# A segment sum in two levels with 32-column matmuls, and gathers four groups ahead

### Which function is being tuned?

```python
h = layernorm(x)
msg = h[src]                                     # 100000 gathered rows
agg = segment_sum(msg, dst, num_segments=n)      # the part that is changed
deg = segment_sum(ones, dst, num_segments=n)
x = x + h @ W_self + (agg / max(deg, 1)) @ W_neigh + b
xn = layernorm(x) * gamma + beta
w = softmax of the top 2 of (xn @ Wr + br)       # per node
x = x + sum over e of w[e] * (gelu(xn @ W1[e] + b1[e]) @ W2[e] + b2[e])
```

### What was edited?

Each tile's matmul now has only 32 columns of weights. Every tile has its own base, the destination of its first edge; its one-hot is 32 wide (`SPAN`), and the four tiles of a group write the four quarters of the partitions of one bank. ScalarE copies that bank to SBUF (`copy_partial`). A second matmul (`move`), with one full one-hot for the group, sums and moves the 128 rows to their nodes in the block window. VectorE adds the moved sum, two slots after the group instead of one, and directly behind the biased rows of its slot instead of at the slot's end. A gather of group t waits until group t-4 is summed. A finished block's steps start a slot later, the dense units are planned closer together early (1.1 for 1.25 slots), and the claims that guard the merges are counted in another way. The set-up computes the bases of tiles and groups by a few small products, and checks that every tile spans under 32 nodes.

```diff
-ROWS_AHEAD = 2
+ROWS_AHEAD = 4
+NODE_HOTS = 6
+SPAN = P // GT
...
-DENSE_GAP = (1.25, 2.3)
+DENSE_GAP = (1.1, 2.3)
...
-            first = max(done_at[n] + 2, AHEAD + ...
+            first = max(done_at[n] + 3, AHEAD + ...
...
+            def copy_partial(t):
+                act.wait_ge(summed, t + 1)
+                if t >= 2:
+                    act.wait_ge(moved, t - 1)
+                act.copy(partial[t % 2], partial_b[:, 0:D + 1]).then_inc(copied, 1)
...
             for t in range(END):
+                if RAW - 1 <= t <= NG:
+                    copy_partial(t - 1)
                 for n in blocks_in(t, "copy"):
                     copy_sums(main, n)
...
             def group(t):
...
-                if t >= 2:
-                    pe.wait_ge(added, t - 1)
+                if t >= 1:
+                    pe.wait_ge(copied, t)
                 for i in range(GT):
-                    last = pe.matmul(bank[t % 2][:, 0:D + 1], onehot[:, q, i, :], group_row(t, i),
-                                     start=(i == 0), stop=(i == GT - 1))
+                    last = pe.matmul(partial_b[i * SPAN:(i + 1) * SPAN, 0:D + 1], tile_hot[q][:, i, :], group_row(t, i),
+                                     start=True, stop=True)
                 last.then_inc(summed, 1)
+
+            def move(t):
+                pe.wait_ge(copied, t + 1)
+                if t >= 1:
+                    pe.wait_ge(added, t)
+                pe.matmul(moved_b[:, 0:D + 1], node_hot[t % NODE_HOTS], partial[t % 2], start=True, stop=True).then_inc(moved, 1)
...
                     results(main, j)
+                if 1 <= t < NG:
+                    move(t - 1)
                 if t < NG:
                     group(t)
...
             def one_hots(t):
...
-                dve.tensor_tensor(onehot[:, q, :, :], iota[:, :].unsqueeze(1).broadcast_to([P, GT, P]),
-                                  target[:, g * GT:(g + 1) * GT].unsqueeze(2).broadcast_to([P, GT, P]),
-                                  ALU.is_equal).then_inc(hot_ready, 1)
+                dve.tensor_tensor(tile_hot[q], iota[:, 0:SPAN].unsqueeze(1).broadcast_to([P, GT, SPAN]),
+                                  target[:, g * GT:(g + 1) * GT].unsqueeze(2).broadcast_to([P, GT, SPAN]), ALU.is_equal)
+                if t >= NODE_HOTS:
+                    dve.wait_ge(moved, t - NODE_HOTS + 1)
+                dve.tensor_scalar(node_hot[t % NODE_HOTS], iota[:, :], place[:, g:g + 1], None, ALU.is_equal).then_inc(hot_ready, 1)
...
             def add_sums(t, blk):
-                dve.wait_ge(summed, t + 1)
+                dve.wait_ge(moved, t + 1)
...
-                    last = dve.scalar_tensor_tensor(out=a, in0=bank[t % 2][:, 0:D + 1], scalar=mask[:, g:g + 1],
+                    last = dve.scalar_tensor_tensor(out=a, in0=moved_b[:, 0:D + 1], scalar=mask[:, g:g + 1],
...
             def group_sums(t):
...
-                add_sums(t - 1, window_of.pop(t - 1))
+                hold(main.normal, len([n for n in range(NB) if block_at["normal"][n] <= t]))
+                add_sums(t - 2, window_of.pop(t - 2))
...
                     hidden_bias(main, main.unit(j), of_tile[j])
+                if 2 <= t < NG:
+                    group_sums(t)
...
-                if 1 <= t < NG:
-                    group_sums(t)
```

More of the change, by code:

```diff
@@ L86, in plan @@
         else:
-            first = max(done_at[n] + 2, AHEAD + math.ceil(FINISH_GAP[0] * min(n, FIRST_LIST + LIST_STEP) + FINISH_GAP[1] * max(n - FIRST_LIST - LIST_STEP, 0)), block_at["turn"][-1] + 3 if n else 0)
+            first = max(done_at[n] + 3, AHEAD + math.ceil(FINISH_GAP[0] * min(n, FIRST_LIST + LIST_STEP) + FINISH_GAP[1] * max(n - FIRST_LIST - LIST_STEP, 0)), block_at["turn"][-1] + 3 if n else 0)
         if n >= late:
@@ L133, in plan @@
     claimed = [(lists[[n for n, _ in lists].index(n)][1], upto) for n, upto in MERGE_CLAIMS]
-    for tiles, upto in (*claimed, (lists[-1][1] - NE, LAST_CLAIM), (lists[-1][1], NB - 3)):
+    for tiles, upto in (*claimed, (lists[-1][1] - UNCLAIMED, LAST_CLAIM), (lists[-1][1], NB - 3)):
         at = max(at, tile_at["add"][tiles - 1] + 4)
@@ L137, in plan @@
             if m not in DENSE_BLOCKS:
-                merges.append((m, tiles, at if tiles < lists[-1][1] - NE and at < NG else None))
+                merges.append((m, tiles, at if tiles <= lists[-2][1] and at < NG else None))
                 at += 2
@@ L211, in build @@
         onehot_flat = onehot[:, :, :, :].rearrange("p a b c -> p (a b c)")
+        tile_hot = [onehot_flat[:, q * P:(q + 1) * P].rearrange("p (i m) -> p i m", i=GT) for q in range(GS)]
+        node_hot = [onehot_flat[:, (GS + q) * P:(GS + q + 1) * P] for q in range(NODE_HOTS)]
+        moving = (GS + NODE_HOTS) * P
+        partial = [onehot_flat[:, moving + s * (D + 1):moving + (s + 1) * (D + 1)] for s in range(2)]
         sums_again = onehot_flat[:, GT * P:GT * P + D]
@@ L243, in build @@
         in_first = sb("in_first", [P, NG])
-        base_f = in_first[0:1, :]
         in_second = sb("in_second", [P, NG])
+        place_i = in_second[:, :].bitcast(I32)
+        place = onehot_flat[:, moving + 2 * (D + 1):moving + 2 * (D + 1) + NG]
+        in_span = sb("in_span", [P, 1])
+        reached = sb("reached", [P, 4])
+        tile_base = target[0:1, :]
         n_missed = sb("n_missed", [P, 2])
@@ L323, in build @@
         trash_out = sem("trash_out")
-        base_ready, base_bc, miss_sum, miss_bc, miss_ready = (
-            sem(n) for n in ("base_ready", "base_bc", "miss_sum", "miss_bc", "miss_ready"))
+        base_ready, ramp_products, miss_sum, miss_ready = (
+            sem(n) for n in ("base_ready", "ramp_products", "miss_sum", "miss_ready"))
         chain = sem("chain")
         gathered = [sem(f"gathered{q}") for q in range(GS)]
-        hot_ready, summed, added = (sem(n) for n in ("hot_ready", "summed", "added"))
+        hot_ready, summed, copied, moved, added = (sem(n) for n in ("hot_ready", "summed", "copied", "moved", "added"))
         m_idx, m_gathered, m_hot, m_sum, m_add, edges_done = (
@@ L345, in ring_of @@
                     return [sem(f"{name}_{n}{s}") for s in range(depth if planned else 1)]
-                self.sums_set = one("sums_set")
+                self.sums_set = None if planned else one("sums_set")
                 self.sums_turned = one("sums_turned")
@@ L461, in slots_at, with added_in, sums_by @@
             return slots_of[:, NB - 1 - n, :] if S.planned else slot_1[:, :]
+        def added_in(t):
+            return min(t + 2, NG)
+        def sums_by(t):
+            return sum(added_in(u) <= t for u in range(NG))
         def dense_in(t):
@@ L705, in take_rows @@
                 if k >= STAGE_BUFFERS:
-                    pool.wait_ge(summed, NG)
+                    pool.wait_ge(moved, NG)
                 else:
@@ L812, in _ @@
             raw_root_of(3)
[L813 to L817, removed]
+            for t in range(RAW - 2):
+                raw_normal(t + 2)
+                copy_partial(t)
+                if t + 4 < RAW:
+                    raw_root_of(t + 4)
             def copy_sums(S, n):
@@ L947, in _ @@
             pe.wait_ge(base_ready, 1)
-            pe.matmul(product_b[:, 0:NG], ones[0:1, :], base_f, start=True, stop=True).then_inc(base_bc, 1)
+            pe.matmul(product_b[:, 0:NT // 2], ones[0:1, :], tile_base[:, 0:NT // 2], start=True, stop=True)
+            pe.matmul(sums_b[:, 0:NT // 2], ones[0:1, :], tile_base[:, NT // 2:NT], start=True, stop=True)
+            of_group = tile_base.rearrange("o (g i) -> o g i", i=GT)
+            for i in range(GT):
+                last = pe.matmul(hidden_b[i * SPAN:(i + 1) * SPAN, 0:NG], ones[0:1, 0:SPAN], of_group[:, :, i], start=True, stop=True)
+            last.then_inc(ramp_products, 1)
             pe.wait_ge(ring_ones, 1 + 2 * (RAW - GS))
@@ L977, in turn_sums @@
                 if S.planned:
-                    pe.wait_ge(added, max(done_at[n] + 1, block_at["turn"][n] - 1))
+                    assert sums_by(block_at["turn"][n] - 1) > done_at[n]
+                    pe.wait_ge(added, sums_by(block_at["turn"][n] - 1))
                     turn(sums_b[:, 0:D], agg[:, b, 0:D])
@@ L1106, in _ @@
             for t in range(END):
+                if t == NG:
+                    move(NG - 1)
                 for n in blocks_in(t, "turn"):
@@ L1143, in _ @@
                     pe.wait_ge(miss_sum, 1)
-                    pe.matmul(small_b[0:1, 0:1], n_missed[:, 0:1], ones[:, 0:1], start=True, stop=True).then_inc(miss_bc, 1)
+                    pe.matmul(small_b[0:1, 2 * D - 1:2 * D], n_missed[:, 0:1], ones[:, 0:1], start=True, stop=True).then_inc(ramp_products, 1)
             pe.wait_ge(miss_ready, 1)
@@ new lines, in one_hots @@
+                if t >= NODE_HOTS:
+                    dve.wait_ge(moved, t - NODE_HOTS + 1)
+                dve.tensor_scalar(node_hot[t % NODE_HOTS], iota[:, :], place[:, g:g + 1], None, ALU.is_equal).then_inc(hot_ready, 1)
```

(52 more changed lines are left out.)

40 lines of the change are left out of this document (16 added, 24 removed).

### What does the profiler show before the change?

One profiled execution on the slowest core, in us unless ns is written; L12 is line 12 of the kernel. 1 busy time (PEld: TensorE's weight loads), 2 busy tenths in 40 slices (PEclk: granted clock), 3 DMA queues, 4 the chain that ended last, 5 costly groups with the idle time before them and its releaser, 6 DMA issues.

```text
span 1371.5 us, 22195 instructions
## 1 busy us (share of the span) xinstructions
PE 1122.6 (82%) x6356; PEld 990.3 (72%) x6357; DVE 861.0 (63%) x2801; ACT 427.6 (31%) x804; POOL 948.0 (69%) x1027
## 2 busy tenths in 40 slices
PE   0357888987996788999888888788798898989977
PEld 0246777887885687898777677677687786877867
DVE  6765565657576475776667567576476765655537
ACT  5612232323242233344233334232333331311221
POOL 5746575767676677676676677677777777777774
PEclk9888999999998899999999999999899999999999
DMA  9778797875545447566654655564577677766766
GB/s 332 254 247 258 241 286 235 266 251 173 181 151 182 141 141 233 180 228 193 192 183 147 197 174 179 177 186 141 187 229 244 211 230 211 247 217 222 226 194 220
DMA packets 174489, 287.57 MB, mean 210 GB/s; under 512 B 25632, under 2 KB 105888, under 8 KB 174240
## 3 DMA queue, kind: packets, MB, share of 16 engines
q1 hardware_dynamic: 123232, 153.76, 34.3%
q0 software_dynamic: 45696, 124.88, 30.2%
q10 hardware_dynamic: 5440, 7.47, 1.6%
HBM read 228.81 MB, written 57.20 MB: 209 GB/s over the span
## 4 chain that ended last, share of the span: by engine, by line
PE 67%; DVE 13%; issue 12%; POOL 3%; DMA 3%; DVEq 1%; SPq 1%; ACT 0%; POOLq 0%; ACTq 0%
PE bank L965 23%; PE bank L1041 16%; PE bank L1067 10%; PE bank L1075 6%; PE bank L953 3%; PE bank L994 3%; PE bank L996 3%; POOL ring L690 2%; DVE agg L1312 2%; DVE heap L1469 1%; DVE onehot L1258 1%; PE bank L1091 1%; DMA heap<-in_x 1%; PE bank L1102 1%; PE bank L1011 1%
## 5 line engine op out<-in xcount | busy, mean ns | idle before, releaser
L690 POOL DMA_INDIRECT ring<-feature_table,src_sb x760 | 742.9, 977 | 342.4 <-issue 204.9
L965 PE MATMUL bank<-ring,onehot 128*128 128x257 f32 x1552 | 412.4, 412 | 186.2 <-issue 126.9
L965 PEld LDWEIGHTS bank<-ring,onehot 128*128 128x128 f32 x1552 | 311.5, 205 | 253.4 <-issue 196.8
L1312 DVE SCALAR_TENSOR_TENSOR agg<-bank,in_first,agg 128x257 f32 x196 | 94.5, 482 | 186.4 <-PE bank L965 122.8
L867 ACT ACTIVATE heap<-heap 128x512 f32<-128x512 f32 x139 | 87.6, 630 | 350.3 <-DVE heap L1469 350.3
L1469 DVE TENSOR_TENSOR heap<-bank,b_sb 128x512 f32<-128x512 f32 x139 | 95.9, 690 | 154.8 <-PE bank L1041 81.2
L1067 PE MATMUL bank<-heap 128*128 x728 | 181.7, 394 | 12.5 <-DVE y_out L1478 6.6
L1041 PE MATMUL bank<-row_t,heap 128*128 128x128 f32 x1456 | 183.2, 281 | 0.6 <-DVE heap L1469 0.6
L1041 PEld LDWEIGHTS bank<-row_t,heap 128*128 128x128 f32 x1456 | 178.1, 198 | 2.2 <-issue 0.8
L1067 PEld LDWEIGHTS bank<-heap 128*128 128x128 f32 x728 | 137.2, 196 | 30.5 <-issue 13.4
L1258 DVE TENSOR_TENSOR onehot<-iota,target 128x512 f32<-128x512 f32 x196 | 134.4, 686 | 7.0 <-DVE xf L1329 5.4
(11 more groups left out here) (190 smaller groups left out, 1269.5 us busy)
## 6 DMA issues: line engine op xcount, KB each, us to landing
heap<-in_w SPq DMA_DIRECT2D x139, 512.0 KB
expert_out<-empty_row SPq DMA_DIRECT2D x68, 256.0 KB
ring<-feature_table,src_sb POOLq DMA_INDIRECT x760
row<-expert_rows SPq DMA_DIRECT2D x91, 128.5 KB, 4.3
xf<-in_x SPq DMA_DIRECT2D x49, 128.0 KB
ff<-feature_table SPq DMA_DIRECT2D x49, 128.0 KB
expert_out<-inside SPq DMA_DIRECT2D x46, 128.0 KB
expert_out<-y_out SPq DMA_DIRECT2D x45, 128.0 KB
```

Source lines behind the costliest of these rows:

```text
L690: pool.indirect_dma_start(group_row(t, i)[:, 0:D], None, x if t < RAW else table, bass.IndirectOffsetOnAxis(src_sb[:, k:k + 1], 0)).then_i ...
L965: last = pe.matmul(bank[t % 2][:, 0:D + 1], onehot[:, q, i, :], group_row(t, i), start=(i == 0), stop=(i == GT - 1))
L1312: last = dve.scalar_tensor_tensor(out=a, in0=bank[t % 2][:, 0:D + 1], scalar=mask[:, g:g + 1], in1=a, op0=ALU.mult, op1=ALU.add)
```

### How fast was the old version?

| | before |
|---|---|
| time, median of 3 | 1377.52 us |
| profiled execution | 1373.36 us, span 1371.5 us |
| TensorE matmuls busy | 1122.6 us (82%) |
| TensorE weight loads busy | 990.3 us (72%) |
| VectorE busy | 861.0 us (63%) |
| ScalarE busy | 427.6 us (31%) |
| GpSimd busy | 948.0 us (69%) |
| mean granted TensorE clock | 0.944 of full speed |

### What happened to the run time?

Faster: a run takes 3.2% less time than it did.

The changed kernel takes 1335.72 us (median of 4 runs, 1332.08 to 1336.55), against 1378.74 us for the kernel before on the same chips: a ratio of 0.968, 95% interval 0.9653 to 0.9707, so 44 us faster. The prediction was 1327 us with a range of 1285 to 1376.

A forecast was written before the change was run, and what follows sets the result against it. The prediction took TensorE and GpSimd to share the limit in the long middle, with GpSimd's nearly unshortened stream capping the gain. GpSimd's refilled idle time summed to about 50 us off, giving 1327 us, range 1285 to 1376.

The forecast's parts named there:

- GpSimd filling its gaps: GpSimd's gather stream: longer run-ahead returns about 30 of 38 idle us in 100 to 300, some 10 per later 200 us.
- the cost of the second level: Per group, one full matmul, 0.44 us, and a ScalarE copy, at most 0.58 us, which ScalarE could bear at 31% busy.
- TensorE's price: Summing matmuls: a group takes 0.87 to 1.5 us for 1.74; 0.2 to 0.5 us saved per group, about 40 to 100 in all.
- a loss at each switch of width: TensorE between narrow and full products: some loss, included in the expected saving of 0.2 to 0.5 us per group.
- VectorE's one-hots: VectorE's one-hot of 0.69 us per group shrinks to a quarter plus 128 columns.
- The objection that the scatters in its stream bound the run-ahead: GpSimd's stream: each scatter needs results of a slot some three earlier, limiting how far GpSimd gets ahead; no size given.
- The forecast's own way to slower: Narrow products run one after another: about 0.6 us x 190 added, run-ahead returns 90, about 1400 us; slower had chance 0.17.
- The floor: GpSimd's stream, nearly unshortened and occupied about 194 of 200 us in the long middle, limits the gain; almost nothing after 900.

### Why was the prediction right in its number and wrong in two of its terms?

The forecast of 1327 us (1285 to 1376) held the measured 1335.7 us, and its direction was right. (Differences here are by the ratio to the kernel before on the same chip.) The main cause of the 44 us is one number of the change: gathers may run four groups ahead instead of two. With that number alone changed in the kernel before, it took 1285.5 us, a gain of 97 us. The rest of the change gives 53 us of that back: with everything but the run-ahead, the changed kernel took 1391.7 us, 8 us more than the kernel before. The forecast named the right source, GpSimd filling its gaps, and gave it about 50 us; it came out near because it sized that gain at half and put the cost of the second level at nothing. These two errors cancelled, and that was luck.

**TensorE's price was sized well.** The forecast took 0.87 to 1.5 us for a group in place of 1.74, less a loss at each switch of width, and 40 to 100 us off TensorE. The eight narrow passes took 0.57 us and the move 0.43 on the chain, so 1.0 us without the gaps. With all narrow products in the same columns the eight passes took 1.87 us, which shows that they had run side by side. TensorE's busy time fell by 80 us: 143 us less for summing, but dearer products elsewhere. VectorE's one-hots were expected at about half of their 0.69 us and took 0.59. The forecast did not add TensorE's saving to its sum, and the runs agree that it was worth little by itself: leaving out three of four summing matmuls in the kernel before, 255 us, brought 65 us, and the change without its run-ahead brought nothing.

**GpSimd's gaps were undersized.** The forecast let GpSimd give back "about 30 of 38 idle us in 100 to 300, some 10 per later 200 us", and called the sum about 50 us (its terms add up to 60). By the same count, busy time plus 0.3 us of issue for each instruction, the idle time of the kernel before from 100 to 900 us was 38 + 22 + 17 + 14 = 91 us. The run-ahead alone gave about all of it back: GpSimd's waits for the sums fell from 136.2 to 20.4 us, and in 100 to 300 us it was occupied for 198.5 of 200 us. The objection that the scatters in its stream bound the run-ahead did not bite. The forecast's own way to slower had the run-ahead return 90 us, which was the better size. What the forecast did not have is the clock: with fewer idle stretches TensorE's mean granted clock rose from 0.944 to 0.962, and the same matmuls took 26 us less. The floor seems to have been read rightly: the fastest kernels with all their gathers stand where GpSimd's stream fills the time.

**The cost of a second level was left out of the sum.** The forecast said that ScalarE "can bear" 196 copies at 31% busy. Its time was never short (0.37 us for each copy), but the place of the copy was wrong: ScalarE stood idle for up to 9.1 us, and 552.7 us in all, in front of a copy that needs the end of TensorE's slot, with copies queued behind it that TensorE needed first. With the copy behind the others the kernel took 1311.1 us, 22 us less. With the one-level sum and the same plan and run-ahead it took 1276.6 us, so 57 us is the whole price of the second level. The other 35 us are not settled. A switch to narrow weights and back took some 0.35 us of TensorE in the one-level kernel, where it cost 12 us in all, and may cost more in the changed one. The addition held up behind TensorE's turn (136.4 us of waits) and the single bank for the moved sum (33.9 us of waits) are argued from the profile alone.

**The place of the addition was not in the sum.** In the changed kernel, where it is two groups behind, the place behind the biased rows is worth 24 us (1363.2 us with it at the slot's end). In the one-level kernel with the run-ahead of four, where it is one group behind, the same place costs 102 us (1380.6 for 1285.5 us).

**The stated way to slower did not come.** For narrow products that run one after another the forecast gave 1400 us. In the changed kernel with all of them put in the same columns, so that they do, the time was 1480 us: this case was priced 80 us too low. Its 0.6 us more per group held (1.87 us and a move of 0.43 for 1.74, before the gaps), so what failed there is the return of 90 us by the run-ahead; how much of it the second level's waits took is not separated.

What remains is a kernel that beats both: the one-level sum with the run-ahead of four and the new plan, 1276.6 us, ratio 0.9269 (0.9232 to 0.9307). The run-ahead alone, at 0.9294 (0.9261 to 0.9326), cannot be told from it.

### What carries over to other kernels?

Before a matmul is made cheaper, price its time by leaving some of it out, and try the cheap parameter of a bundle alone: here one number was worth 97 us and the large rewrite beside it lost 53. Price a cost in the kernel where it will stand: a switch of width that is nearly free where GpSimd sets the time need not be so elsewhere. When engines run fixed streams side by side, a new hop between them costs by where it stands in each stream, not by its length; put it behind whatever the other engines need first, and let it lag far enough that its input is there. An engine that alternates waits with the one it feeds has too short a loop, even where both look 70 to 85% busy.

### What did the runs show of the hardware?

Four fp32 products of 128x32 by 128x257, eight passes, took 0.57 us in four different column groups and 1.87 us in one; with full weights a group took 1.74 us. A weight load of 32 columns took 109 ns (median) for 190 ns of a full one. The first narrow load came 0.33 us after the last full one, and a full load 0.41 us after the last narrow one. One needless narrow product in front of each group lengthened the group's full products from 1.74 to 1.94 us on the chain, yet 196 of them moved the whole kernel, whose GpSimd was full, by only 12 us. In the kernel before, a group that followed 4.92 us of idle time ran at a granted clock of 0.50 and took 3.77 us for 1.99; the mean granted clock was 0.944 there, 0.962 with the longer run-ahead alone, and 0.889 with three of four summing matmuls left out. Two VectorE instructions of 128x128 (288 and 303 ns) cost hardly less than one of 128x512 (686 ns).
